# Attention with probabilities normalised before their transposes, transposed weighted values, and a rotary swap by DMA

### What is the reference?

```python
q = (rms_norm(h @ q_a_w, q_a_ln_w) @ q_b_w).reshape(B, S, NH, DQK)       # 32 heads
q_pass, q_rot = q[..., :DN], apply_rope(q[..., DN:], pos)
kv = (rms_norm(c_kv, kv_a_ln_w) @ kv_b_w).reshape(B, S, NH, DN + DV)
scores = (einsum('bqhd,bkhd->bhqk', q_pass, k_pass) + einsum('bqhd,bkd->bhqk', q_rot, k_rot)) * scale
p = softmax(where(causal, scores, min), axis=-1)
out = einsum('bhqk,bkhd->bqhd', p, v).reshape(B, S, NH * DV) @ o_w
def apply_rope(x, pos):
    x1, x2 = x[..., :d // 2], x[..., d // 2:]
    return concatenate([x1 * cos - x2 * sin, x1 * sin + x2 * cos], axis=-1)
```

### What was edited?

The rows of the exponentials are summed on ScalarE as they are made, VectorE inverts the sums, and GpSimd scales the probabilities before TensorE transposes them. The weighted values are made transposed, in two products with the latents as weights (one for each half of the 128 rows), which write what the projection reads; the transposes of outputs and the normalisation of weighted values are gone. ScalarE copies the rotary half of a query job as it stands, and two DMAs in SBUF swap its halves. The jobs, scores, weighted values and projections stand in a new order on each engine, the projection is split over two quads, the absorbed output weights of a group are made at once, the loads of group weights are issued between the swaps, and one part of the scan moves behind the last group.

```diff
-QUAD_PARTS = {6: (0,), 7: (1,), 8: (2,), 9: (3, 4), 10: (5,), 11: (6,), 12: (7, 8), 13: (9, 10), 14: (11,), 15: (12,)}
-BETWEEN = [(0, part) for part in range(13, PARTS)] + [(w, part) for w in range(1, WAVES) for part in range(PARTS)]
+QUAD_PARTS = {7: (0,), 8: (1,), 9: (2,), 10: (3, 4), 11: (5,), 12: (6,), 13: (7, 8), 14: (9, 10), 15: (11,)}
+BETWEEN = [(0, part) for part in range(12, PARTS)] + [(w, part) for w in range(1, WAVES) for part in range(PARTS)]
 MCOL = 128 + 2 * QR2 + KVLR + 2 * DR
 VCOL = KVLR + D
 LEAD = 6
-MW_SLOTS = (6, 7, 8, 10)
-WO_SLOTS = (2, 3)
+MW_SLOTS = (6, 8, 10, 11)
+WO_SLOT = 2
+Y_SLOTS = (1, 2)
...
+            def swap_halves(job, par):
+
+                half, out = DR // 2, qs[:, par, :]
+                sp.wait_ge(qs_set, job + 1)
+                now(sp, q_set, job - 1)
+                sp.dma_start(out[KVLR:KVLR + half, :], qraw[KVLR + half:, par, :]).then_inc(qs_in[par], 16)
+                sp.dma_start(out[KVLR + half:, :], qraw[KVLR:KVLR + half, par, :]).then_inc(qs_in[par], 16)
 
...
+            def times_sine(job, par, turn):
+
+                pool.wait_ge(qs_in[par], 32 * turn)
+                part = by_b(qs[:, par, :])
+                pool.tensor_tensor(part, part, over_b(rope[:, 1, :]), ALU.mult).then_inc(qu_set, 1)
+
+            def scale_probs(n, m):
+
+                pool.wait_ge(pinv_set, n + 1)
+                pool.tensor_tensor(p[:, m % 2, :, :], p[:, m % 2, :, :],
+                                   pinv[:, m % 2, :].unsqueeze(2).to_broadcast([128, HG, S]), ALU.mult
+                                   ).then_inc(scaled, 1)
 
...
             def pool_group(gi, first, last):
                 for k in range(QUADS):
-                    if k + LEAD < QUADS or not last:
-                        times_sine(QUADS * gi + k + LEAD)
+                    m = k + LEAD - 1
+                    if m < QUADS or not last:
+                        times_sine(QUADS * gi + m, m % 2, QUADS // 2 * gi + m // 2 + 1)
+                    scale_probs(QUADS * gi + k, k)
...
-            def normalise(n):
-
-                pv = bank(PV_BANK)[:, 0:HG * (KVLR + 1)].rearrange("p (h c) -> p h c", h=HG)
-                dve.wait_ge(pv_done, n + 1)
-                dve.reciprocal(rsum[:, :], pv[:, :, KVLR]).then_inc(rsum_set, 1)
-                dve.wait_ge(rsum_set, n + 1)
-                now(dve, oT_done, n)
-                dve.tensor_tensor(o[:, :, :], pv[:, :, 0:KVLR],
-                                  rsum[:, :].unsqueeze(2).to_broadcast([128, HG, KVLR]), ALU.mult
-                                  ).then_inc(o_done, 1)
+            def invert_sums(n, m):
+
+                dve.wait_ge(p_done, n + 1)
+                dve.reciprocal(pinv[:, m % 2, :], rsum[:, m % 2, :]).then_inc(pinv_set, 1)
 
...
             def dve_group(gi, first, last):
                 for k in range(QUADS):
                     n = QUADS * gi + k
-                    if k or not first:
-                        normalise(n - 1)
-                    more = k + LEAD - 1 < QUADS or not last
-                    if more:
-                        take_query(n + LEAD - 1, k + LEAD - 1)
+                    invert_sums(n, k)
+                    if k + LEAD - 1 < QUADS or not last:
+                        add_sine(n + LEAD - 1, k + LEAD - 1)
                     if k + 1 < QUADS or not last:
                         negative_max(n + 1, k + 1)
-                    if more:
-                        add_sine(n + LEAD - 1, k + LEAD - 1)
+                    if k + LEAD < QUADS or not last:
+                        take_query(n + LEAD, k + LEAD)
                     if k or not first:
                         outputs_low(n - 1, k - 1 + QUADS)
-                    if k % BC == 1 and (k > 1 or not first):
-                        add_outputs(NCH * gi + k // BC - 1, (k // BC - 1) % NCH)
-                    if k in WO_SLOTS:
-                        j = WO_SLOTS.index(k)
-                        wo_low(NP * gi + j, j)
+                    for m in range(KT):
+                        if k % BC == Y_SLOTS[m] and (k >= BC or not first):
+                            add_outputs(NCH * gi + k // BC - 1, (k // BC - 1) % NCH, m)
+                    if k == WO_SLOT:
+                        wo_low(gi)
                     if k in MW_SLOTS and not last:
...
             def exponentials(n, m):
                 act.wait_ge(max_done, n + 1)
                 now(act, pT_done, n - 1)
                 for hd in range(HG):
                     last = act.activation(p[:, m % 2, hd, :], bank(S_BANK + m % 2)[:, hd * S:hd * S + S], ACT.Exp,
-                                          bias=nmax[:, m % 2, hd:hd + 1])
+                                          bias=nmax[:, m % 2, hd:hd + 1], accum_out=rsum[:, m % 2, hd:hd + 1])
                 last.then_inc(p_done, 1)
 
-            def probs_out(n):
+            def probs_out(n, m):
                 act.wait_ge(pT_done, n + 1)
-                now(act, pv_done, n)
-                act.activation(pT[:, :, :].rearrange("p h q -> p (h q)"), bank(PT_BANK), ACT.Copy
+                now(act, pv_done, n - 1)
+                act.activation(pT[:, m % 2, :, :].rearrange("p h q -> p (h q)"), bank(PT_BANK), ACT.Copy
                                ).then_inc(pT_set, 1)
 
...
-            def swap_halves(job):
-
-                half = DR // 2
+            def rotary_out(job, par, turn):
+
                 act.wait_ge(qp_done, job + 1)
-                now(act, qu_set, job)
-                act.activation(qs[KVLR:KVLR + half, :], bank(Q_BANK)[KVLR + half:, :], ACT.Copy)
-                act.activation(qs[KVLR + half:, :], bank(Q_BANK)[KVLR:KVLR + half, :], ACT.Copy).then_inc(qs_set, 1)
+                now(act, qs_in[par], 32 * turn)
+                act.activation(qraw[KVLR:, par, :], bank(Q_BANK)[KVLR:, :], ACT.Copy).then_inc(qs_set, 1)
 
...
             def act_group(gi, first, last):
                 for k in range(QUADS):
-                    n = QUADS * gi + k
-                    probs_out(n)
+                    n, lead = QUADS * gi + k, k + LEAD
+                    if k or not first:
+                        probs_out(n - 1, k - 1 + QUADS)
+                    if lead < QUADS or not last:
+                        rotary_out(n + LEAD, lead % 2, QUADS // 2 * gi + lead // 2)
+                    if k or not first:
+                        outputs_high(n - 1, k - 1 + QUADS, NCH * gi + (k - 1) // BC)
                     if k + 1 < QUADS or not last:
                         exponentials(n + 1, k + 1)
-                    if k or not first:
-                        outputs_high(n - 1, k - 1 + QUADS, NCH * gi + (k - 1) // BC)
-                    if k + LEAD < QUADS or not last:
-                        swap_halves(n + LEAD)
-                    if k in WO_SLOTS:
-                        j = WO_SLOTS.index(k)
-                        wo_high(NP * gi + j, j, KT * NCH * gi)
+                    if k == WO_SLOT:
+                        wo_high(gi, KT * NCH * gi)
...
             def transpose_probs(n, m):
-                pe.wait_ge(p_done, n + 1)
+                pe.wait_ge(scaled, n + 1)
                 now(pe, pT_set, n)
                 for j in range(HG):
                     last = pe.transpose(bank(PT_BANK)[:, j * S:(j + 1) * S], p[:, m % 2, j, :], ident[:, :])
             def weigh_values(n, m):
 
                 pe.wait_ge(pT_set, n + 1)
-                now(pe, o_done, n)
-                for j in range(HG):
-                    last = mm(bank(PV_BANK)[:, j * (KVLR + 1):(j + 1) * (KVLR + 1)], pT[:, j, :],
-                              ckv[:, m % QUADS, :], True, True)
+                now(pe, oTl_set, n)
+                for a in range(2):
+                    last = mm(bank(PV_BANK)[a * KVLR:(a + 1) * KVLR, 0:NP * S], ckv[:, m % QUADS, :],
+                              pT[:, m % 2, a::2, :], True, True)
                 last.then_inc(pv_done, 1)
 
-            def transpose_outputs(n):
-                pe.wait_ge(o_done, n + 1)
-                now(pe, oTl_set, n)
...
             def pe_group(gi, first, last):
                 for k in range(QUADS):
                     n = QUADS * gi + k
+                    if k + LEAD < QUADS or not last:
+                        queries(n + LEAD, k + LEAD, gi + (k + LEAD) // QUADS)
                     if k + 1 < QUADS or not last:
                         scores(n + 1, k + 1, n - k + (k + 1) // BC * HG + HG)
+                    if k or not first:
+                        weigh_values(n - 1, k - 1 + QUADS)
+                    for m in range(KT):
+                        if k % BC == Y_SLOTS[m] and (k >= BC or not first):
+                            project_outputs(NCH * gi + k // BC - 1, (k // BC + 1) % 2, gi if k >= BC else gi - 1, m)
                     transpose_probs(n, k)
-                    if k or not first:
-                        transpose_outputs(n - 1)
-                    if k % BC == 1 and (k > 1 or not first):
```

(153 more changed lines are left out.)

37 lines of the change are left out of this document (13 added, 24 removed).

### What did one profiled run look like?

The page is one execution under the profiler, slowest core; times in us unless marked ns, Lnnn a source line. Parts: engine busy times, 40 slices in busy tenths (PEclk is TensorE's granted clock), DMA queues, the critical chain, the costliest instruction groups (busy, mean ns, idle before and its releaser), DMA issues. The chain is left out here.

```text
span 1256.8 us, 19231 instructions
## 1 busy us (share of the span) xinstructions
PE 1095.7 (87%) x6140; PEld 900.8 (72%) x6140; DVE 750.8 (60%) x1388; ACT 619.3 (49%) x1412; POOL 388.2 (31%) x329
## 2 busy tenths in 40 slices
PE   6995899999999999999999987427888888887997
PEld 3673788888888888888878876315666676676786
DVE  1344566666666666666766866565665756656432
ACT  1222667666676666666666853224334343434322
POOL 1102222222222222222222531242452444435322
PEclk9885899999999999999999997658989999999999
DMA  4000000000000000000020100200000000000000
GB/s 147 1 1 30 22 2 30 22 31 1 21 29 21 29 0 21 29 21 8 21 79 0 50 22 9 74 27 1 9 0 26 8 0 0 25 8 0 17 1 17
DMA packets 11587, 27.00 MB, mean 21 GB/s; under 512 B 1609, under 2 KB 6025, under 8 KB 11529
## 3 DMA queue, kind: packets, MB, share of 16 engines
q1 hardware_dynamic: 11547, 26.49, 6.8%
HBM read 24.38 MB, written 2.10 MB: 21 GB/s over the span
## 5 line engine op out<-in xcount | busy, mean ns | idle before, releaser
L438 POOL TENSOR_TENSOR qu<-qs,rope 128x512 f32<-128x512 f32 x128 | 163.1, 1274 | 467.3 <-ACT qs L944 467.3
L920 ACT ACTIVATE p<-ps,nmax 128x128 f32<-128x128 f32 x512 | 145.8, 370 | 55.4 <-DVE nmax L630 50.9
L512 POOL TENSOR_TENSOR actl<-act_t,acth 128x512 fp32r<-128x512 f32 (+1 forms) x68 | 88.9, 1308 | 185.1 <-ACT acth L1041 184.9
L1050 PEld LDWEIGHTS ps<-ckv,pT 128*128 128x128 f32 x1024 | 134.4, 192 | 12.0 <-ACT pT L927 1.1
L1050 PEld LDWEIGHTS ps<-ka,qa 128*128 128x128 f32 x1024 | 137.0, 195 | 3.6
L1050 PE MATMUL ps<-ka,qa 128*128 128x128 f32 x1024 | 137.1, 278 | 0.0
L1041 ACT ACTIVATE acth<-act_t 128x512 fp32r<-128x512 f32 (+1 forms) x68 | 42.9, 631 | 177.9 <-DVE act_t L853 177.7
L1050 PE MATMUL ps<-ckv,pT 128*128 128x65 f32 x1024 | 129.1, 269 | 0.6 <-ACT pT L927 0.6
L927 ACT ACTIVATE pT<-ps 128x512 f32<-128x512 f32 x128 | 76.5, 598 | 104.2 <-PE ps L1201 104.0
L943 ACT ACTIVATE qs<-ps 32x512 f32<-32x512 f32 x128 | 75.4, 589 | 82.7 <-PE ps L1050 80.5
L648 DVE TENSOR_TENSOR oTl<-ps,oTh 128x256 fp32r<-128x256 f32 x128 | 54.3, 424 | 100.2 <-ACT oTh L934 100.1
(11 more groups left out here) (173 smaller groups left out, 2265.3 us busy)
## 6 DMA issues: line engine op xcount, KB each, us to landing
raw_m<-in_head SPq DMA_DIRECT2D x8, 896.0 KB, 4.7
raw_v<-in_head SPq DMA_DIRECT2D x8, 640.0 KB, 4.1
stage<-in_wgu SPq DMA_DIRECT2D x8, 528.0 KB, 3.6
x<-in_xT SPq DMA_DIRECT2D x4, 512.0 KB, 6.5
v<-in_ctx SPq DMA_DIRECT2D x8, 256.0 KB, 3.1
stage<-in_wd SPq DMA_DIRECT2D x4, 512.0 KB, 7.1
out<-x SPq DMA_DIRECT2D x4, 512.0 KB, 3.2
qaw<-in_qaw SPq DMA_DIRECT2D x1, 256.0 KB, 4.0
```

The lines of the kernel that those rows point to most:

```text
L438: pool.tensor_tensor(by_b(qu[:, :]), by_b(qs[:, :]), over_b(rope[:, 1, :]), ALU.mult).then_inc(qu_set, 1)
L512: pool.tensor_tensor(actl[0:w, f % 3, :], act_t[0:w, f % 2, :], f32(acth[0:w, f % 3, :]), ALU.subtract).then_inc(actl_set, 1)
L920: last = act.activation(p[:, m % 2, hd, :], bank(S_BANK + m % 2)[:, hd * S:hd * S + S], ACT.Exp, bias=nmax[:, m % 2, hd:hd + 1])
L1050: return pe.matmul(out, lhsT, rhs, start=start, stop=stop, **kw)
```

### How long did it take before?

| what | value |
|---|---|
| time, median of 3 runs | 1261.04 us (1258.72 to 1261.29) |
| the profiled execution's own time | 1258.62 us |
| its span in the profile | 1256.8 us |
| TensorE, busy | 1095.7 us (87%) |
| TensorE weight loads, busy | 900.8 us (72%) |
| VectorE, busy | 750.8 us (60%) |
| ScalarE, busy | 619.3 us (49%) |
| GpSimd, busy | 388.2 us (31%) |
| attention, 170 to 826 us of the span: TensorE busy | 600.29 of 656.00 us, granted clock 0.96 |
| ScalarE copy of one rotary half, line 943 | 589 ns, 128 times; line 944 587 ns |
| exponentials of one head, line 920 | 370 ns, 512 times |
| maxima of a quad, line 630 | 680 ns, 128 times |
| context load, 256 KB, issue to landing | 3.1 us |

### What happened to the run time?

Run time went up by 2.4%.

The changed kernel takes 1290.52 us (median of 3 runs, 1288.38 to 1292.27) against 1261.04 us before: a ratio of 1.0238, 95% interval 1.0207 to 1.0269. It is slower by 2.4%.

A forecast was written before the change was run, and what follows sets the result against it. The prediction took TensorE to bound the attention stage. From 1261 us it took off 42 for output transposes and added 8 for returning waits and 8 for the ends: 1219, likeliest 1232 us, range 1208 to 1264.

The forecast's parts named there:

- TensorE is the bound in the attention: Attention stage: TensorE sets the pace, 5.0 us a quad on average, and hardly idles.
- the output transposes give back 0.33 us a quad: TensorE, each quad: 0.22 us of weight loads and 0.11 us of waits go, 42 us over 128 quads.
- the 7.0 of the products' row: TensorE's wait for the normalised output, taken as 7.0/64 = 0.11 us a quad in the transposes' saving.
- weighting the values in two products of 256 columns gives nothing: TensorE, weighted values: four instructions at 0.23 us are 0.92 us, against 0.96 us today, so no gain expected.
- the forecast's sum of 1219 us: Whole kernel: 1261 - 42 + 8 + 8 = 1219 us; likeliest case put at 1232 us for imperfect hiding.
- the work ahead of the transposes ends half a microsecond early, so that a few waits return, 8 us: Each quad: maxima, exponentials, reciprocal and scaling end about half a microsecond before TensorE's transposes; returning waits add 8 us.
- the slack of GpSimd: GpSimd in attention: a second multiply of about 1.3 us is added, with 226.9 of its 320 us idle.
- the latency of the DMA: Rotary swap: its DMA is estimated at 2 to 3 us, which a quad of lead should hide.
- it would end slower, if at all, by a late DMA and TensorE's waits for scaled probabilities, 1296 us: Attention: late swap DMA delays GpSimd's scaling, TensorE waits 0.6 us a quad, 77 us against 42 saved; slower overall 0.19.
- the ends lose 8 us: First six queries each wait for a DMA; last group's GpSimd has low weight parts beside two multiplies; together 8 us.

### Why was the prediction wrong?

**The main cause.** VectorE adds the sine part of a query ahead of the row maxima, and works its list in order. The sine comes late from GpSimd, and the maxima wait behind the addition. Behind the maxima wait the exponentials, and also VectorE's taking of the next query job (it reads the product from PSUM, times the cosine; the queries' only bank is free after that). TensorE's next queries wait for the taking. With nothing but this addition moved behind the maxima and the taking, the changed kernel took 1209.37 instead of 1290.52 us: 81 us, against the 29 us that the change lost.

**Why the sine is late and the addition slow.** The sine is late in two ways. In four quads of a group GpSimd stands in the low rotary parts until a copy of ScalarE that comes behind the exponentials, and begins the next sine only then; with these parts one quad later the kernel took 1252.33 us. In other quads GpSimd waits for the swap's DMA: of the 23.2 us that the addition waits for sines between 205 and 390 us, about half follows a sine that had waited for it. With the swap made by ScalarE the kernel took 1280.41 us.

The addition is slow because the sine's end releases both it, on VectorE, and the scaling, on GpSimd, so that they start within 0.1 us of each other. The addition then takes 1.51 instead of 0.69 us, and with the scaling cut to 1 column of 128 the kernel took 1241.48 us (a part of that may be the shorter scaling). The Trainium skill, "SBUF — State Buffer", section "Who interferes with whom", says that a VectorE instruction with two SBUF inputs contends with a GpSimd instruction that reads SBUF, and that issue order decides which one blocks. The trace agrees: with the scaling first by 0.07 us the addition took 1.51 us, with the addition first by 0.05 us it took 0.69 us and the scaling 1.54 instead of 1.04 us. These gains overlap and are not to be added.

**That TensorE is the bound in the attention.** Right before, and it was taken to stay so. After the change a quad takes 5.33 us between 400 and 720 us with TensorE waiting 37.2 us for taken jobs and 15.9 us for scaled probabilities. The bound had become a chain over three engines.

**That the output transposes give back 0.33 us a quad.** The mechanism stands: the transposes and their waits are gone, but no run takes their worth apart (the row of their weight loads has 12.4 us of waits for VectorE in 320, where the forecast took the 7.0 of the products' row). With the addition moved back, seven groups take 512.6 us from the first maxima to those of the last group, against 559.6 us before: 0.42 us in each of 112 quads, all savings and new waits together.

**That weighting the values in two products of 256 columns gives nothing.** This term was mis-sized. As such a product shows 405 ns an instruction, about what 512-column ones show, it was given their pace of 0.23 us; its own pace is read from the starts. In the changed kernel:

```profile
509.57 0.20 PEld L1071 LDWEIGHTS ps<-pT,ckv 128*64 128x64 f32 x4
...
510.15 0.19 PEld L1071 LDWEIGHTS ps<-oTh,woh 128*128 128x128 f32 x1 [0.39 <-issue]
```

The four instructions hold the queue 510.15 - 509.57 = 0.58 us where the eight of the kernel before held it 0.96: 0.38 us a quad, 49 us over 128 quads, if nothing else waited. So the two savings promise 0.33 + 0.38 = 0.71 us a quad, of which 0.42 is seen with the addition moved back; that this kernel's 1209.37 us come near the forecast's sum of 1219 us is partly luck, as a gain that was left out stands against waits that were left out too.

**That the work ahead of the transposes ends half a microsecond early, so that a few waits return, 8 us.** This is the step that failed. No row shows the half microsecond. The chain from maxima to scaled probabilities was followed, and the slack of GpSimd and the latency of the DMA were weighed, but not what the new order on VectorE puts ahead of the maxima. The addition of the sine part appears nowhere in the sum. It is 0.7 us of work and also a wait for another engine, placed in front of the instruction that everything else hangs on: in place of the 8 us, its place ahead of the maxima cost 81 us. Before, it stood behind the maxima, and waited for GpSimd 4.0 us in the whole execution.

**That it would end slower, if at all, by a late DMA and TensorE's waits for scaled probabilities, 1296 us.** The size was near by luck, the mechanism mostly not. GpSimd idles 90.7 us of 320 for the DMA, which takes 2.0 us from issue to landing, as estimated. But with the swap made by ScalarE and no DMA the kernel still took 1280.41 us: 10 us less, as the sum of 16.4 us that came back in the first seven groups and 5.4 us lost at the start. That run has a second copy of 0.59 us on ScalarE in each quad, so that it doesn't price the DMA alone; it shows that a late DMA is not the main cause. And TensorE waited longer for the query bank (37.2 us of 320) than for scaled probabilities (15.9).

**That the ends lose 8 us.** The sum was right, not the parts, by the two profiles. Up to the first maxima the change is 4.0 us faster, not slower. From the first maxima of the last group (693.39 before, 714.70 after) to the last addition of outputs (795.67 and 823.14) it loses 6.2 us, where GpSimd's low parts of weights wait for ScalarE's copies in four quads of 8.4 to 8.9 us. Here too the addition's place is the cause: with it moved back this stretch took 98.8 us, against 102.3 before and 108.4 in the change. Behind that it loses another 6.1 us, with the addition moved back as well; one more part of the scan stands there now, and no run took that apart. With the 25.3 us of the seven groups that makes the 33.6 us between the spans.

**The clock.** From the fourth group on a group takes 85.3 to 85.7 us in the change, where the third takes 82.4. The windows view gives a granted clock of 0.96 between 400 and 720 us (1.00 before; the change, too, has 1.00 between 205 and 390 us). The timeline of the changed kernel shows the eight score loads at either level:

```profile
501.62 0.19 PEld L1071 LDWEIGHTS ps<-qn1h,mwh 128*128 128x128 f32 x1 [1.57 <-DVE qa L647]
...
503.24 2.06 PEld L1071 LDWEIGHTS ps<-ka,qa 128*128 128x128 f32 x8
...
508.37 1.09 PEld L1071 LDWEIGHTS ps<-ka,qa 128*128 128x128 f32 x8
```

2.06 against 1.09 us is about the ratio of 2.4 to 1.2 GHz. The first comes 1.6 us after a wait of 1.57 us on TensorE; with the addition moved back the clock is 1.00 between 400 and 640 us. The four groups are about 3 us longer each, 12 us, which goes with the lower clock and is part of the 81 us. That the waits lowered the clock was not tried apart.

### What carries over to other kernels?

An instruction in an in-order list costs its own time and also whatever it waits for, charged to everything behind it: before reordering an engine with slack, ask for each instruction what it waits for, and keep late inputs behind the instruction that the critical engine needs next. When work is moved to GpSimd, look at what VectorE runs at the same moment, and have one event not release both. Price a matmul by the distance between starts, not by the duration that the profile shows.

### What did the runs show of the hardware that was not expected?

When this two-input VectorE addition over SBUF and this GpSimd multiply over SBUF start within 0.1 us of each other, the one that starts second is slower, in all 123 quads in which this happened: the addition takes 1.51 instead of 0.69 us (85 quads), the multiply 1.54 instead of 1.04 us (38).

Row sums made beside the exponentials add an instruction for each head. Groups by form of the changed kernel, 400 to 720 us:

```profile
L942 ACT ACTIVATION_READ_ACCUMULATOR p<-ps,nmax 128x1 f32 x240 | 50.0, 208 | 0.0
```

They overlap what follows in part: one head's exponentials start 0.34 to 0.36 us after the last one's. From the start of a quad's first exponentials to the end of its last instruction there it takes 1.50 us, before 1.14: 0.36 us more on the way from maxima to scaled probabilities, which the prediction didn't count.

A float32 product with 256 moving columns and 64 columns of weights shows as two instructions. The two products of a quad, which write rows 0 to 63 and 64 to 127, hold the queue for 0.58 us in the changed kernel, on average 0.58/4 = 0.145 us an instruction; the row's mean duration for them is 414 ns. Whether the two halves of the rows matter to this pace was not tried.
